# VectorE's loop over expert tiles as one line of steps with a table each

## The diff under test

VectorE's loop no longer comes in pairs of tiles with four variants each, chosen by two values of one table. It runs one tile per turn of the loop; buffers of rows are picked by a register (one If picks the half that is turned), and each conditional step looks up a table of its own (here: this tile opens an expert; late: the next tile opens one and this one does not; alone: both). The accumulate stands before the low part of mid, up is turned before gate, and SyncE issues its loads in that order. ScalarE uses the same lookups, and casts the high parts of down ahead of the high part of mid. The routing fills the tables. The core of the diff (the rest renames the buffers where they are read):

```diff
-            tables = self.sb(ctx, "tile_tables", [SWITCH_AT + 1, TILES + 1], I32)
+            tables = self.sb(ctx, "tile_tables", [2 * SWITCH_AT + 1, 2 * (TILES + 1)], I32)
             self.expert = tables[0:1, 0:TILES]
             self.used_tiles = tables[0:1, TILES:TILES + 1]
-            self.switch = tables[SWITCH_AT:SWITCH_AT + 1, 0:TILES + 1]
+            self.tables = [tables[k * SWITCH_AT:k * SWITCH_AT + 1, :] for k in (1, 2)]
...
                 link(nc.vector.memset(same[:], float(OLD)))
-                link(nc.vector.tensor_tensor(same[:, 1:TILES], te[:, 1:TILES], te[:, 0:TILES - 1], ALU.is_equal))
-                link(nc.vector.scalar_tensor_tensor(same[:, 1:TILES], same[:, 1:TILES], float(OLD), te[:, 1:TILES],
+                here, late, alone, after = (same[:, k, :] for k in range(4))
+                link(nc.vector.tensor_tensor(here[:, 1:TILES], te[:, 1:TILES], te[:, 0:TILES - 1], ALU.is_equal))
+                link(nc.vector.scalar_tensor_tensor(here[:, 1:TILES], here[:, 1:TILES], float(OLD), te[:, 1:TILES],
                                                     ALU.mult, ALU.max))
-                link(nc.vector.tensor_copy(self.switch, same[SWITCH_AT:W, :]))
+                link(nc.vector.memset(here[:, 0:1], 0.0))
+                link(nc.vector.tensor_scalar(opens[:], here, float(E), float(OLD), ALU.is_lt, ALU.mult))
+                nc.vector.tensor_tensor(late[:, 0:TILES], here[:, 1:TILES + 1], opens[:, 0:TILES], ALU.max)
+                link(nc.vector.tensor_tensor(after[:, 1:TILES], here[:, 0:TILES - 1], opens[:, 1:TILES], ALU.max))
+                link(nc.vector.tensor_scalar(opens[:], opens[:], -1.0, float(OLD), ALU.mult, ALU.add))
+                link(nc.vector.tensor_tensor(alone[:, 0:TILES], here[:, 1:TILES + 1], opens[:, 0:TILES], ALU.max))
+                for k in range(2):
+                    at = slice((k + 1) * SWITCH_AT, (k + 1) * SWITCH_AT + 1)
+                    link(nc.vector.tensor_copy(self.tables[k], same[at, 2 * k:2 * k + 2, :].rearrange("p k t -> p (k t)")))
...
-            xg = [sb(f"xg{b}", [P, D]) for b in range(2)]
+            xg = sb("xg", [P, 2, D])
             xt = sb("xt", [P, DB, P])
-            x_hi = [sb(f"x_hi{b}", [P, DB, P], F32R) for b in range(2)]
-            x_lo = [sb(f"x_lo{b}", [P, DB, P], F32R) for b in range(2)]
+            x_hi = sb("x_hi", [P, 2 * DB, P], F32R)
+            x_lo = sb("x_lo", [P, 2 * DB, P], F32R)
...
-            def switch_at(eng, n):
-                return eng.value_load(self.switch[0:1, bass.ds(n, 1)], min_val=1, max_val=OLD)
+            HERE, LATE, ALONE, AFTER = range(4)
+
+            def entry(eng, table, n):
+
+                return eng.value_load(self.tables[table // 2][0:1, bass.ds(table % 2 * (TILES + 1) + n, 1)], min_val=0,
+                                      max_val=OLD)
...
-            def by_switch(eng, t, body):
-
-                if isinstance(t.n, int) and t.n == 0:
-                    e_next = switch_at(eng, 1)
-                    when(eng, e_next < E, lambda: body(e_next, 0), lambda: body(None, 0))
-                    return
-                e_next, e_down = switch_at(eng, t.n + 1), switch_at(eng, t.n)
-                when(eng, e_next < E,
-                     lambda: when(eng, e_down < E, lambda: body(e_next, e_down), lambda: body(e_next, None)),
-                     lambda: when(eng, e_down < E, lambda: body(None, e_down), lambda: body(None, None)))
+            def found(eng, table, n, body):
+
+                e = entry(eng, table, n)
+                when(eng, e < E, lambda: body(e))
...
-                def expert(e, e_next):
+                def expert(e, e_next, e_after):
                     if keeps:
-                        load_after(GATE, e, DOWN, e)
-                        load_after(UP, e, UP, e_next)
                         load_after(DOWN, e, GATE, e_next)
                         sp.dma_start(kept_rows(e), turned_gd[:]).then_inc(down_moved, 16)
+                        load_after(UP, e_next, UP, e_after)
+                        load_after(GATE, e_next, DOWN, e_next)
                     else:
-                        load_after(GATE, e, GATE, e_next)
-                        load_after(UP, e, UP, e_next)
                         sp.wait_ge(lo_done[GATE], e * PAIRS + PAIRS)
                         sp.dma_start(turned_gd[:], kept_rows(e)).then_inc(down_moved, 16)
-
-                with sp.Fori(0, E - 1) as j:
-                    expert(j, j + 1)
-                expert(E - 1, E - 1)
+                        load_after(UP, e_next, UP, e_after)
+                        load_after(GATE, e_next, GATE, e_after)
+
                 if keeps:
+                    load_after(GATE, 0, DOWN, 0)
+                    load_after(UP, 0, UP, 1)
+                else:
+                    load_after(GATE, 0, GATE, 1)
+                    load_after(UP, 0, UP, 1)
+                with sp.Fori(0, E - 2) as j:
+                    expert(j, j + 1, j + 2)
+                expert(E - 2, E - 1, E - 1)
+
+                if keeps:
+                    load_after(DOWN, E - 1, GATE, E - 1)
+                    sp.dma_start(kept_rows(E - 1), turned_gd[:]).then_inc(down_moved, 16)
                     sp.wait_ge(down_moved, E * 16)
+                else:
+                    sp.wait_ge(lo_done[GATE], E * PAIRS)
+                    sp.dma_start(turned_gd[:], kept_rows(E - 1)).then_inc(down_moved, 16)
+                sp.wait_ge(nat_in[GATE], E * 64 + 64)
...
                 def tile(t, last=False):
 
                     first = isinstance(t.n, int) and t.n == 0
 
-                    def middle(e_up=None):
-                        if e_up is not None:
-                            act.wait_ge(gu_done, t.n + 1)
-                            hi(UP, e_up)
-                        act.wait_ge(mt_done, t.n + 1)
-                        nc.scalar.copy(m_hi[:].rearrange("p k t -> p (k t)"), ps_m[:]).then_inc(mhi_done, 1)
-
-                    def body(e_next, e_down):
-                        if not last:
-                            x_parts(At(t.n + 1, None, 1 - t.par))
-                        act.wait_ge(gate_done, t.n + 1)
-                        if not first:
-                            act.wait_ge(mt_done, t.n)
-                        nc.scalar.activation(by_block(mid), by_column(ps_g), ACT.Silu).then_inc(silu_done, 1)
-                        if e_down is None:
-                            if e_next is not None:
-                                hi(GATE, e_next)
-                            middle(e_next)
-                        else:
-                            middle()
-                            if not first:
-                                act.wait_ge(down_done, t.n)
-                            hi(DOWN, e_down)
-                            if e_next is not None:
-
-                                hi(GATE, e_next)
-                                hi(UP, e_next)
-
-                    by_switch(act, t, body)
+                    def next_parts(e):
+                        hi(GATE, e)
+                        act.wait_ge(gu_done, t.n + 1)
+                        hi(UP, e)
+
+                    if not last:
+                        x_parts(At(t.n + 1, None, 1 - t.par))
+                    act.wait_ge(gate_done, t.n + 1)
+                    if not first:
+                        act.wait_ge(mt_done, t.n)
+                    nc.scalar.activation(by_block(mid), by_column(ps_g), ACT.Silu).then_inc(silu_done, 1)
+                    if first:
+                        hi(DOWN, 0)
+                    else:
+                        found(act, LATE, t.n, next_parts)
+                        act.wait_ge(down_done, t.n)
+                        found(act, HERE, t.n, lambda e: hi(DOWN, e))
+                    act.wait_ge(mt_done, t.n + 1)
+                    nc.scalar.copy(m_hi[:].rearrange("p k t -> p (k t)"), ps_m[:]).then_inc(mhi_done, 1)
+                    found(act, ALONE, t.n, next_parts)
...
-                def turn_x(t, first=False):
-                    dve.wait_ge(xg_in[t.par], t.half * 64 + 64)
-                    if not first:
-                        dve.wait_ge(xlo_done, t.n)
-                    nc.vector.transpose(xt[:].rearrange("p k (b s) -> p b k s", s=Q),
-                                        xg[t.par][:].rearrange("p (b k r) -> p b k r", b=4, r=Q)).then_inc(xt_done, 1)
-
-                def x_parts(t):
-                    dve.wait_ge(xhi_done, t.n + 1)
-                    nc.vector.tensor_tensor(x_lo[t.par][:], xt[:], x_hi[t.par][:].bitcast(F32),
+                def turn_x(n, first=False):
+
+                    dve.wait_ge(xg_in[0], (n >> 1) * 64 + 64)
+                    if not first:
+                        dve.wait_ge(xg_in[1], ((n + 1) >> 1) * 64)
+                        dve.wait_ge(xlo_done, n)
+
+                    def turn_half(par):
+                        nc.vector.transpose(xt[:].rearrange("p k (b s) -> p b k s", s=Q),
```

(133 more changed lines are left out.)

## The computation

```python
def _L0_ffn_ref(hidden_states, gate_weight, up_weight, down_weight, topk_idx, topk_weight):
    ...
    xs = x[tok_sorted]
    g = jax.lax.ragged_dot(xs, jnp.swapaxes(gate_weight, 1, 2), group_sizes)
    u = jax.lax.ragged_dot(xs, jnp.swapaxes(up_weight, 1, 2), group_sizes)
    hmid = jax.nn.silu(g) * u
    o = jax.lax.ragged_dot(hmid, jnp.swapaxes(down_weight, 1, 2), group_sizes)
    o = o * flat_weight[perm][:, None]
    y = jnp.zeros((n, h), dtype=x.dtype).at[tok_sorted].add(o)
    ...
x = x + 0.5 * _L0_ffn_ref(_layernorm(x, axis=-1), ...)
x = x + _L0_attn_ref(_layernorm(x, axis=-1), ...)
x = x + 0.5 * _L0_ffn_ref(_layernorm(x, axis=-1), ...)
```

## Where the time went without the edit

| what | us |
|---|---|
| median of three runs | 7495.26 (7482.37 to 7495.97) |
| the profiled execution's own time | 7489.16 |
| its span | 7487.5 |
| PE busy in the span | 6864.5 (92%) |
| DVE busy | 4244.2 (57%) |
| ACT busy | 2323.5 (31%) |
| POOL busy | 1897.6 (25%) |

### Its profile

The page is one execution under the profiler, slowest core; times in us unless marked ns, Lnnn a source line. Parts: engine busy times, 40 slices in busy tenths (PEclk is TensorE's granted clock), DMA queues, the critical chain, the costliest instruction groups (busy, mean ns, idle before and its releaser), DMA issues. The chain is left out here.

```text
span 7487.5 us, 109772 instructions
## 1 busy us (share of the span) xinstructions
PE 6864.5 (92%) x32880; PEld 5469.7 (73%) x32881; DVE 4244.2 (57%) x5782; ACT 2323.5 (31%) x3591; POOL 1897.6 (25%) x2164
## 2 busy tenths in 40 slices
PE   4799999999999978999997999969999999999997
PEld 2577777777777766888876777757777777777776
DVE  8565565556566646666664433435555555555554
ACT  5222222222222214555553222222223222232221
POOL 0333333333333330000000000013434334333333
PEclk9899999999999988999998999989999999999999
DMA  8777777767878752111102232256566665656663
GB/s 293 177 191 177 183 191 178 181 170 191 190 179 195 183 139 81 46 48 45 50 35 109 106 112 101 104 135 167 164 166 168 161 163 165 168 165 172 166 179 114
DMA packets 608797, 1105.34 MB, mean 148 GB/s; under 512 B 45538, under 2 KB 447458, under 8 KB 596192
## 3 DMA queue, kind: packets, MB, share of 16 engines
q1 hardware_dynamic: 462432, 663.04, 36.6%
q0 software_dynamic: 127872, 408.00, 17.6%
q10 hardware_dynamic: 18432, 33.56, 1.2%
HBM read 825.51 MB, written 306.18 MB: 151 GB/s over the span
## 5 line engine op out<-in xcount | busy, mean ns | idle before, releaser
L718 POOL DMA_INDIRECT m_xg<-normalized_rows,m_x_at x1080 | 1137.9, 1054 | 474.5 <-issue 256.4
L77 PE MATMUL m_ps_g<-m_w_hi,m_x_hi 128*128 128x512 f32 x2112 | 899.7, 426 | 94.8 <-DVE m_x_lo L935 77.3
L858 ACT CAST m_m_hi<-m_ps_m 128x512 fp32r<-128x512 f32 x266 | 155.9, 586 | 2641.5 <-PE m_ps_m L809 2641.5
L78 PE MATMUL m_ps_g<-m_w_lo,m_x_hi 128*128 128x512 f32 x2112 | 871.8, 413 | 0.0
L79 PE MATMUL m_ps_g<-m_w_hi,m_x_lo 128*128 128x512 f32 x2112 | 868.6, 411 | 0.0
L77 PE MATMUL m_ps_o<-m_w_hi,m_m_hi 128*128 128x512 f32 x2112 | 841.4, 398 | 15.7 <-DVE m_w_lo L922 7.9
L79 PE MATMUL m_ps_o<-m_w_hi,m_m_lo 128*128 128x512 f32 x2112 | 840.3, 398 | 0.0
L78 PE MATMUL m_ps_o<-m_w_lo,m_m_hi 128*128 128x512 f32 x2112 | 840.0, 398 | 0.0
L79 PE MATMUL m_ps_u<-m_w_hi,m_x_lo 128*128 128x512 f32 x2112 | 838.5, 397 | 0.0
L77 PE MATMUL m_ps_u<-m_w_hi,m_x_hi 128*128 128x512 f32 x2112 | 838.1, 397 | 0.0
L78 PE MATMUL m_ps_u<-m_w_lo,m_x_hi 128*128 128x512 f32 x2112 | 837.8, 397 | 0.0
(11 more groups left out here) (258 smaller groups left out, 12438.0 us busy)
## 6 DMA issues: line engine op xcount, KB each, us to landing
m_nat_gate_down<-n_L_ffn_gate_weight_dram SPq DMA_DIRECT2D x264, 512.0 KB
m_nat_up<-in_L_ffn_up_weight_dram SPq DMA_DIRECT2D x264, 512.0 KB, 14.2
m_nat_gate_down<-n_L_ffn_down_weight_dram SPq DMA_DIRECT2D x128, 512.0 KB, 10.6
turned_down_weights<-m_turned_gate_down SPq DMA_DIRECT2D x32, 2048.0 KB, 18.3
m_turned_gate_down<-turned_down_weights SPq DMA_DIRECT2D x32, 2048.0 KB, 8.8
attention_weights<-s_prob_t ACTq DMA_DIRECT2D x128, 256.0 KB, 2.4
v_prob_t<-attention_weights SPq DMA_DIRECT2D x32, 1024.0 KB, 5.7
m_xg<-normalized_rows,m_x_at POOLq DMA_INDIRECT x1080, 4.0
```

The source lines that it names most:

```text
L77: nc.tensor.matmul(out, x_hi, w_hi, start=start, stop=False)
L78: nc.tensor.matmul(out, x_hi, w_lo, start=False, stop=False)
L718: nc.gpsimd.indirect_dma_start(xg[t.par][:, b * 256:(b + 1) * 256], None, self.xn.rearrange("n (a h) -> (n a) h", a=4), bass.IndirectOffse ...
L858: nc.scalar.copy(m_hi[:].rearrange("p k t -> p (k t)"), ps_m[:]).then_inc(mhi_done, 1)
```

## On the chip

Change in run time: +1.6%.

The changed kernel takes 7611.03 us (median of four runs, 7609.09 to 7614.14) against 7494.26 us: ratio 1.016, 95% interval 1.0142 to 1.0177, so 117 us slower.

The account below looks back on a forecast made before the run. TensorE bounds both expert stages, held up by VectorE once per expert. About 100 us in the second stage, first stage about cancelling, routing 3 us: given as some 85, taken as 80; 7575 us, range 7475 to 7650.

Parts of the forecast that it names:

- The delay per opening in the second stage: Second stage, each of 31 openings: VectorE's low parts start 2.1 us later, plus 0.4 us of lookups; 2.5 us, 78 us altogether.
- VectorE's lookups: Five lookups per tile mostly hide behind queued work; 0.4 us put on the path.
- The tile after a stall: Second stage, tile following an opening's stall: slower, adding a third more to the 78 us, about 100 us together.
- The first stage: First expert stage: 2.5 us per opening is met by two gains, store and sums waits; the two about cancel.
- The wait for the sums: First stage: the wait for the sums, 0.5 us per tile, falls into the gap before mid-low.
- The store's wait: First stage: turning up before gate covers the turned down weights' store wait, 39.4 us over 20 openings, 2.0 us each.
- The accumulate's earlier place: VectorE in an opening: the accumulate goes ahead of mid-low and fills the gap left by its later start.
- The routing's additions: Routing: a few more operations cost 3 us.

## Looking back

### Why the prediction was right, and where its terms were off

**The main cause** of the 117 us is the order of ScalarE's casts in the tile that opens an expert (an opening): the four high parts of the down weights (3.90 us) stand ahead of the high part of mid, for which VectorE's chain waits. With ScalarE's order alone put back the changed kernel took 7374.48 us, 237 us less; with that order alone brought into the kernel before it took 7638.82 us, 147 us more. The prediction named this and forecast 7575 us, slower, in a range of 7475 to 7650; 7611.03 lies inside.

- **The delay per opening in the second stage**, forecast as 2.1 us of later casts and 0.4 us of lookups, is 2.84 us in TensorE's stall, the wait of its transposes of mid for VectorE's product (5.11 against 2.27). The lookup that costs there is ScalarE's, not VectorE's. It stands between the wait for the down product and the four casts. These start 0.52 us after the start of the down product's last matmul with ScalarE's order brought in alone, and 1.21 us after it in the changed kernel: the lookup is 0.69 us. The Trainium skill, "Advanced Engine Details and Errata", section "Control Flow Timing", puts a compare-and-branch at about 108 ns. That is less than the 0.69 us, which also hold the load of the table's entry. VectorE's low parts of down start 4.42 us after that matmul before and 7.38 us after the change; of these 2.96 us, the lookup leaves 2.27 us to the later casts. An opening with the order alone (two lines), and then one of the changed kernel:

```profile
6028.59 0.40 PE L79 MATMUL m_ps_o<-m_w_hi,m_m_lo 128*128 128x512 f32 x1
6029.11 3.89 ACT L842 CAST m_w_hi<-m_turned_gate_down 128x1024 fp32r<-128x1024 f32 x4 [10.66 <-PE m_ps_o L79]
...
6020.84 0.40 PE L79 MATMUL m_ps_o<-m_w_hi,m_m_lo 128*128 128x512 f32 x1
6022.05 3.90 ACT L863 CAST m_w_hi<-m_turned_gate_down 128x1024 fp32r<-128x1024 f32 x4 [11.34 <-PE m_ps_o L79]
```

- **VectorE's lookups hide**, as forecast, behind the work that is queued: in the second stage no gap stands on its path. In the first they cost 0.6 us per opening (12.3 us of "issue" idle time over 20 openings), where one lookup more stands between the turn of the rows and the low parts. With the accumulate put back between these two, that idle time was 2.2 us.
- **The tile after a stall**, taken as a third more and read off one opening, grew by a fifth: over the openings of the second stage (m2) it takes 18.87 us on average before and 19.46 after (by the starts of mid's casts), 0.6 us for 2.84 us of stall. It holds two things, of which the prediction saw one. In the opening it was read from TensorE runs at its full rate behind the stall; the loss of 0.79 us is mostly a late start of gate, 1.20 us after the transposes against 0.36 us in a tile without a stall, with a gap of 0.54 us. Behind the longer stall after the change that distance is 1.16 us, no more. Only in other openings is the clock part of it. TensorE's timeline before, from the four transposes on, in that opening:

```profile
6055.49 0.66 PE L809 MATMUL m_ps_m<-ident,m_mid 128*128 128x128 f32 x4 [2.27 <-DVE m_mid L951]
6056.69 0.49 PE L77 MATMUL m_ps_g<-m_w_hi,m_x_hi 128*128 128x512 f32 x1 [0.54 <-issue]
6057.02 0.39 PE L78 MATMUL m_ps_g<-m_w_lo,m_x_hi 128*128 128x512 f32 x1
```

And after, where the stall is 5.07 us; below it the stretches around it with their lengths and busy times (PE, PEld, DVE, ACT, POOL, each with its count), then the granted clock, the DMA share and GB/s:

```profile
6043.61 1.12 PE L830 MATMUL m_ps_m<-ident,m_mid 128*128 128x128 f32 x4 [5.07 <-DVE m_mid L975]
6044.77 0.79 PE L77 MATMUL m_ps_g<-m_w_hi,m_x_hi 128*128 128x512 f32 x1
6045.36 0.63 PE L78 MATMUL m_ps_g<-m_w_lo,m_x_hi 128*128 128x512 f32 x1
6045.79 0.63 PE L79 MATMUL m_ps_g<-m_w_hi,m_x_lo 128*128 128x512 f32 x1
...
6047.16 0.39 PE L77 MATMUL m_ps_g<-m_w_hi,m_x_hi 128*128 128x512 f32 x1
6047.39 0.40 PE L78 MATMUL m_ps_g<-m_w_lo,m_x_hi 128*128 128x512 f32 x1
```

```profile
6021.00:6039.00 18.00, 17.54 (x78) 13.80 (x75) 13.83 (x13) 5.92 (x7) 8.14 (x8) 1.00 0.22 61
6039.00:6044.20 5.20, 0.59 (x3) 0.59 (x4) 5.20 (x6) 0.00 (x0) 0.00 (x0) 0.92 1.04 201
6044.20:6052.00 7.80, 7.75 (x30) 5.95 (x29) 3.68 (x4) 1.98 (x3) 1.02 (x1) 0.84 1.14 200
6052.00:6063.00 11.00, 11.00 (x52) 8.85 (x50) 0.69 (x1) 0.26 (x1) 4.27 (x7) 1.00 1.10 255
```

Here the products start 0.43 us apart, the 1.2 GHz level, until 6046.64, and then 0.23 us apart, the 2.4 GHz level. The Trainium skill, "TensorE: Matmul & The Clock Gate", part 1, says that the throttled level is the default and activity releases it; the trace agrees, with 0.92 and 0.84 around the stall and 1.00 elsewhere.

- **The first stage** was taken to cancel, 2.5 us of delay against 2.0 us of a vanished wait for a store and 0.5 us for the sums. This is the term that failed: the stage lost 0.64 us per opening, 19.9 us. Both waits left the path, but the sizes were off on both sides. The delay is some 3.4 us, the 2.84 us above and the 0.6 us of VectorE's lookups. The wait for the sums was spread over all 83 tiles; on the path of the 20 openings it was 23.1 us, 1.15 us each, as in this opening before the change:

```profile
1531.96 1.28 DVE L941 SCALAR_TENSOR_TENSOR m_sums<-m_ps_o,slot_weight,m_sums 128x1024 f32<-128x1024 f32 x1 [1.19 <-DMA m_sums<-after_first_moe,m_sums_at]
1533.16 4.62 DVE L922 TENSOR_TENSOR m_w_lo<-m_turned_gate_down,m_w_hi 128x1024 fp32r<-128x1024 f32 x4
1539.51 4.63 DVE L916 STREAM_TRANSPOSE m_turned_gate_down<-m_nat_gate_down 128x1024 f32<-128x1024 f32 x4 [1.73 <-DMA turned_down_weights<-m_turned_gate_down]
```

So some 3.4 us meet some 3.1 us, and TensorE's stall grew by 0.37 us (5.84 against 5.47); the rest of the 0.64 us is not taken apart. The store's wait did vanish (39.4 us to none), but turning up before gate was only part of the reason. The delay that ScalarE's order brings covers the store by itself in the kernel before: brought in alone, with gate still turned first, it left 0.8 us. With the delay taken away, 43.1 us of that wait came back with up turned first. In the changed kernel both are needed: with gate turned first again, and the loads in their old order, 27.3 us of the wait came back and the kernel took 44 us more (7655.01 against 7611.03).
- **The accumulate's earlier place** pays as forecast, inside the gap that the late cast opens: with it put back behind the low part of mid the changed kernel took 7682.54 us, 72 us more.
- **The routing's additions** were put at 3 us; ScalarE's first cast of gate starts 4.26 us later (192.89 to 197.15). By the second cast of mid that is made up: it comes 3.2 us earlier than before (258.72 against 261.95).

The forecast's own addition slipped as well: its terms, 100 us for the second stage, nothing for the first and 3 us for the routing, make 103 us, and not the 85 that it gives or the 80 that it takes. That is 23 of the 36 us by which 7575 us falls short. The second stage, put at 100 us, lost 105.7; this is partly luck, as a stall put too small (2.5 against 2.84 us) met a slower tile put too large (0.8 against 0.6 us).

The store of the turned down weights lands a median of 20.0 us after its issue in the changed kernel, against 18.4 before. With the accumulate alone put back behind the low part of mid it is 18.2 us, so the accumulate's earlier place makes it later. Through which transfers stays open.

### What to carry to other kernels

When conditional steps are straightened into one line, compare the new order with the old one on each engine that feeds the path: here one cast of 0.59 us that slipped behind 3.90 us of casts cost more than all else in the change gained (237 us against 118). A wait that disappears can have been covered by a new delay ahead of it, and it returns when the delay is mended. The lookups cost time here only where nothing was queued ahead of them: 0.69 us on ScalarE right behind its wait for the down product, 0.6 us on VectorE in the first stage, and nothing on VectorE's path in the second.

### What the runs showed beyond expectation

The same change without the slip, 7374.48 us, is 1.6% faster than the kernel before, so the rest of the change pays. In the second stage TensorE's stall is 1.27 us per opening against 2.27 before, a difference near the accumulate's 1.28 us; no run parts the new loop from the places of the accumulate and the turns. A stall of the same 2.27 us left TensorE at its full rate in one opening of m2 before (the tile after it 18.10 us) and was followed by a stretch at half rate in the next (19.60 us, products 0.43 us apart). After the change openings with 5.1 us of stall are followed by tiles of 18.9 to 20.2 us.
